# A Mamba-2 and mixture-of-experts layer: weight layout in DRAM, order of transfers, and warm-up products

### Which function is being tuned?

```python
xn = layernorm(x)
# attention branch (s)
h  = rmsnorm(xn, ln1)
z, xBC, dt = split(h @ in_proj.T)            # 2048, 2176, 32 columns
xBC = silu(causal_conv4(xBC) + conv_b)       # x, B, C
dt = softplus(dt + dt_bias); A = -exp(A_log)
h_t = exp(A*dt) * h_{t-1} + dt * x_t * B_t   # per head
y   = C_t . h_t + D * x_t
a   = rmsnorm(y * silu(z), mnorm) @ out_proj.T
x1  = xn + a
s   = x1 + (silu(gate) * up) @ mlp_out.T     # gate, up = rmsnorm(x1, ln2) @ mlp_in.T
# expert branch (g)
g   = silu(top2_experts(xn) + shared_expert(xn))
out = x + s * g
```

### Which lines change?

Every weight tensor that is loaded in parts is laid out in DRAM so that each part is one gapless block (on the host, before the launch); the bytes of each transfer and their place in SBUF are the same. `load_wz(1)` moves ahead of the decays' broadcasts and `load_gu(2)` behind the first three of them. The warm-up products are 13 instead of 10 and read the language's constant tensor instead of a tile that VectorE fills; the tile `decay_t` gets a place of its own.

```diff
-WARM = (10, 2)
+WARM = (13, 2)
...
-        warm = sb("warm", [P, 512], BF16)
-        decay_t = warm[0:HEADS, :].bitcast(F32).rearrange("h (s t) -> h s t", s=2)
+        decay_t = sb("decay_t", [HEADS, 2, P])
...
-                sp.dma_start(wx_sb[:, cols], wx[:, cols]).then_inc(loaded_wx[n], 16)
+                sp.dma_start(wx_sb[:, cols], wx[P * cols.start:P * cols.stop].rearrange("(p n) -> p n", p=P)).then_inc(loaded_wx[n], 16)
-                sp.dma_start(wz_sb[:, :, cols], wz[:, :, cols]).then_inc(loaded_wz[half], 16)
+                sp.dma_start(wz_sb[:, :, cols], wz[half]).then_inc(loaded_wz[half], 16)
-                sp.dma_start(wgu_sb[:, n, :], wgu[:, n]).then_inc(loaded_gu[n], 16)
+                sp.dma_start(wgu_sb[:, n, :], wgu[n]).then_inc(loaded_gu[n], 16)
...   # wo, mi and x in the same way
             load_gu(0)
             load_gu(3)
+            load_wz(1)
+            load_decays(0)
+            load_carried()
             load_gu(2)
-            load_decays(0)
-            load_wz(1)
-            load_carried()
             load_decays(1)
             load_wo(0)
...
-                made(dve.memset(warm[:], 1.0), "warm_ready")
...
             def open_clock_gate(n):
+                some = nc.const_aps.tensor(1.0, [P, 512], BF16)
                 for _ in range(n):
-                    pe.matmul(bank[7][:, :], warm[:, 0:P], warm[:], start=True, stop=True)
-
-            reached(pe, "warm_ready")
+                    pe.matmul(bank[7][:, :], some[:, 0:P], some, start=True, stop=True)
+
             open_clock_gate(WARM[0])
```

More of the change, by code:

```diff
@@ L196, in build @@
         stored = sem("stored")
-        names = ("warm_ready", "power_ready", "ones_ready", "stats_step", "var_ready", "rstd_ready", "normed",
+        names = ("power_ready", "ones_ready", "stats_step", "var_ready", "rstd_ready", "normed",
                  "xnT_ready", "first_zeroed", "exp_a_ready", "neg_ready", "e_ready", "u_ready", "ln_ready",
@@ L287, in load_wo @@
                 tiles = slice(half * CT // 2, (half + 1) * CT // 2)
-                sp.dma_start(wo_sb[:, tiles, :], wo[:, tiles]).then_inc(loaded_wo[half], 16)
+                sp.dma_start(wo_sb[:, tiles, :], wo[half]).then_inc(loaded_wo[half], 16)
             def load_wd():
@@ L293, in load_mi @@
             def load_mi(n):
-                sp.dma_start(mi_sb[:, n, :], mi[:, n]).then_inc(loaded_mi[n], 16)
+                sp.dma_start(mi_sb[:, n, :], mi[n]).then_inc(loaded_mi[n], 16)
             def load_mo():
@@ L299, in load_mo @@
                 sp.dma_start(mo_sb, mo).then_inc(loaded_mo, 16)
-            sp.dma_start(x_sb[:, PRE, :], x[:, PRE, :]).then_inc(loaded_x[PRE], 16)
+            sp.dma_start(x_sb[:, PRE, :], x[PRE]).then_inc(loaded_x[PRE], 16)
             sp.dma_start(pack_a[:], pack_a_in).then_inc(loaded_a, 16)
@@ L713, in begin @@
             def begin():
-                act.dma_start(x_sb[:, OWN, :], x[:, OWN, :]).then_inc(loaded_x[OWN], 16)
+                act.dma_start(x_sb[:, OWN, :], x[OWN]).then_inc(loaded_x[OWN], 16)
                 act.dma_start(pack_b[:], pack_b_in).then_inc(loaded_b, 16)
@@ L1214 @@
     down_rows = np.concatenate([a["L0_ffn_exp_wd"].transpose(0, 2, 1).reshape(NE * FF, HID), a["L0_ffn_shared_wd"].T])
-    gu = np.stack([gate_rows, up_rows]).reshape(2, NBLK, BLK, KH, P).transpose(4, 1, 0, 3, 2).reshape(P, NBLK, GUB)
-    mlp = a["L0_attn_mlp_in_w"].reshape(2, MBLK, 512, KH, P).transpose(4, 1, 0, 3, 2).reshape(P, MBLK, MIB)
+    gu = np.stack([gate_rows, up_rows]).reshape(2, NBLK, BLK, KH, P).transpose(1, 4, 0, 3, 2).reshape(NBLK, P, GUB)
+    mlp = a["L0_attn_mlp_in_w"].reshape(2, MBLK, 512, KH, P).transpose(1, 4, 0, 3, 2).reshape(MBLK, P, MIB)
     after = np.arange(P)[:, None] > np.arange(P)[None, :]
@@ L1237, in pack, with halves @@
         return np.concatenate([cols[n].reshape(P, c) for n, c in parts], 1)
+    def halves(w):
+        return np.stack(np.split(w, 2, 2 if w.shape[1] == KH else 1))
     shared = {
-        "wx": np.concatenate([units[u].reshape(P, -1) for u in X_ORDER], 1),
+        "wx": np.concatenate([np.concatenate([units[u].reshape(P, -1) for u in c], 1).ravel() for c in WX_CHUNKS]),
         "wgu": gu,
-        "wz": rows(proj[:DIN].T, KH),
+        "wz": halves(rows(proj[:DIN].T, KH)),
         "wd": rows(np.pad(down_rows, ((0, FT * P - FFALL), (0, 0))), FT),
-        "wo": rows(a["L0_attn_out_proj_w"].T, CT),
+        "wo": halves(rows(a["L0_attn_out_proj_w"].T, CT)),
         "mi": mlp,
@@ L1256 @@
         before = x[b, half - 1] if half else np.zeros((P, HID), f32)
-        own = {"x": np.ascontiguousarray(np.stack([before, x[b, half]], 1))}
+        own = {"x": np.ascontiguousarray(np.stack([before, x[b, half]]))}
         feeds.append({f"in_{n}": w for n, w in (own | shared | {"pack_c": packs_c[half]}).items()})
```

### What did one profiled run look like?

One profiled execution on the slowest core, in us unless ns is written; L12 is line 12 of the kernel. 1 busy time (PEld: TensorE's weight loads), 2 busy tenths in 40 slices (PEclk: granted clock), 3 DMA queues, 4 the chain that ended last, 5 costly groups with the idle time before them and its releaser, 6 DMA issues.

```text
span 91.9 us, 1496 instructions; the slowest of 8 cores (85.1 to 91.9 us)
## 1 busy us (share of the span) xinstructions
PE 85.8 (93%) x489; PEld 69.3 (75%) x489; DVE 54.3 (59%) x129; ACT 49.8 (54%) x116; POOL 34.7 (38%) x33
## 2 busy tenths in 40 slices
PE   3969999999979999999998999999999999999970
PEld 1317987888738987896995698967888988887960
DVE  2263100199991998899409999997073039942331
ACT  2202200477159999983990499545994079225310
POOL 0050000000005055566700999999965200643300
PEclk9999999999999999999999999999999999999999
DMA  1969999999510998999989999989992000000001
GB/s 14 293 154 237 334 349 360 303 322 327 211 57 11 293 225 273 205 178 193 164 289 412 415 365 317 318 294 360 432 392 111 0 0 0 0 0 0 7 0 57
DMA packets 4406, 19.00 MB, mean 207 GB/s; under 512 B 496, under 2 KB 1456, under 8 KB 3248
## 3 DMA queue, kind: packets, MB, share of 16 engines
q1 hardware_dynamic: 4016, 18.64, 66.6%
q10 hardware_dynamic: 384, 0.28, 0.9%
HBM read 18.75 MB, written 0.16 MB: 206 GB/s over the span
## 4 chain that ended last, share of the span: by engine, by line
PE 63%; DMA 25%; DVE 4%; SPq 3%; issue 1%; POOL 1%; ACT 0%; ACTq 0%; DVEq 0%
DMA cp<-decay_rows 19%; PE bank L961 14%; PE bank L1054 8%; PE bank L1078 7%; PE bank L997 5%; PE bank L1035 4%; PE bank L1095 4%; DMA x_sb<-in_x 4%; PE bank L1114 3%; DMA decay_rows<-warm 2%; PE bank L1025 2%; PE bank L1098 2%; SPq L283 2%; PE bank L987 2%; PE bank L1009 2%; PE bank L949 2%
## 5 line engine op out<-in xcount | busy, mean ns | idle before, releaser
L864 POOL TENSOR_TENSOR acc<-acc,last_tap 128x506 f32<-128x506 f32 x6 | 7.6, 1261 | 32.2 <-DVE acc L345 32.2
L345 DVE SCALAR_TENSOR_TENSOR acc<-bank,pack_b,acc 128x255 f32<-128x255 f32 (+2 forms) x36 | 15.0, 473 | 7.8 <-ACT acc L658 7.0
L961 PE MATMUL bank<-xrT,wx_sb 128*128 128x256 f32 x68 | 18.4, 433 | 0.0
L961 PEld LDWEIGHTS bank<-xrT,wx_sb 128*128 128x128 f32 x68 | 14.8, 222 | 2.6
L997 PE MATMUL bank<-wgu_sb,xr 128*128 128x352 f32 x40 | 13.0, 464 | 0.5 <-ACT carry L750 0.5
L658 ACT ACTIVATE acc<-bank,pack_b 128x256 f32<-128x256 f32 x16 | 8.9, 567 | 6.5 <-PE bank L961 6.4
L869 POOL TENSOR_TENSOR m<-m,s_own 128x512 f32<-128x512 f32 x8 | 10.1, 1272 | 1.6 <-DVE m L361 1.0
L997 PEld LDWEIGHTS bank<-wgu_sb,xr 128*128 128x128 f32 x40 | 7.1, 190 | 4.4 <-ACT carry L750 1.1
L361 DVE TENSOR_TENSOR_SCAN m<-m,bank 128x512 f32<-128x512 f32 x8 | 9.5, 1206 | 0.0
L987 PEld LDWEIGHTS bank<-xrT,wz_sb 128*128 128x128 f32 x64 | 7.6, 192 | 0.3
L987 PE MATMUL bank<-xrT,wz_sb 128*128 128x128 f32 x64 | 7.8, 275 | 0.0
(11 more groups left out here) (127 smaller groups left out, 135.6 us busy)
## 6 DMA issues: line engine op xcount, KB each, us to landing
wgu_sb<-in_wgu SPq DMA_DIRECT2D x5, 704.0 KB, 17.3
wz_sb<-in_wz SPq DMA_DIRECT2D x2, 1024.0 KB, 14.0
m<-decay_rows SPq DMA_DIRECT2D x2, 1024.0 KB, 13.7
wo_sb<-in_wo SPq DMA_DIRECT2D x2, 1024.0 KB, 22.8
mi_sb<-in_mi SPq DMA_DIRECT2D x2, 1024.0 KB, 32.2
wd_sb<-in_wd SPq DMA_DIRECT2D x1, 1792.0 KB, 29.8
wx_sb<-in_wx SPq DMA_DIRECT2D x3, 512.0 KB, 9.7
cp<-decay_rows SPq DMA_DIRECT2D x2, 512.0 KB, 16.2
```

What stands on the lines that cost most here:

```text
L345: ins = dve.scalar_tensor_tensor(a, pb[:, jj * SEQ:jj * SEQ + SEQ - s], conv_w[:, tile, TAPS - 1 - s:TAPS - s], a, ALU.mult, ALU.add)
L864: made(pool.tensor_tensor(place, place, last_tap_place(unit)[:, :, TAPS - 1:SEQ], ALU.add), "last_tap_ready")
L961: ins = pe.matmul(pb[:, jj * SEQ:jj * SEQ + SEQ], w[:, k, jj * P:jj * P + P], xrT[:, k, :], start=(k == 0), stop=(k == KH - 1))
```

### What were the times without the change?

| what | value |
|---|---|
| time, median of 3 executions | 93.81 us (92.52 to 93.89) |
| span of the profiled execution, core 7, the slowest | 91.9 us |
| spans of the 8 cores | 85.1 to 91.9 us |
| busy: TensorE, VectorE, ScalarE, GpSimd | 93%, 59%, 54%, 38% of the span |
| chain that ended last | PE 63%, DMA 25%, of which `cp<-decay_rows` 19% |
| that transfer in the chain, from its issue to its landing | 17.48 us |
| x for the first transposes lands on core 7 | at 4.03 us |
| transposes of x begin on core 7, on core 5 | at 6.69 us, at 5.77 us |
| granted clock on core 3 from 44 to 52 us | 0.79 |
| the expert block behind the wait for `cp` on core 3 (line 997, 8 products) | 4.06 us in the chain, 2.37 us on core 7 |
| `gate_z(2)` waits for z's second half | 0.6 us on core 3, 1.2 us on core 0 |
| packets: all, under 2 KB | 4406, 1456 |

### Faster or slower?

Change in run time: -5.4%.

The changed kernel takes 88.18 us (median of 6 executions, 87.96 to 88.78) against 93.62 us for the kernel before (6 executions, 92.52 to 93.89): a ratio of 0.946, 95% interval 0.940 to 0.951. In the profiled execution the slowest core spans 86.5 us, and its own measured time is 88.78 us. Ratios compare undisturbed executions alone; medians and ranges are of all.

The account below looks back on a forecast made before the run. TensorE was taken to bound the kernel, busy for 93% of the slowest core's span; cores 3 and 7 each falling to 87.0 us, plus 1.9 us to measured time, gave 88.9 us, with gapless tenths 88.7 us, range 86.8 to 92.2.

Parts of the forecast that it names:

- the slowest core sets the time and that cores 3 and 7 must both come down near core 5's 85.1 us: Across identical cores ending between 85.1 and 91.9 us: the last sets the time; cores 3 and 7 lag core 5.
- The sum: Slowest core's span near 87.0 us plus 1.9 us between span and measured time: 88.9 us, gapless reads perhaps some tenths more.
- the order removes core 3's wait of 2.6 us and the 1.5 us of lower clock behind it: TensorE on core 3: `cp` lands 3 us or more earlier and both terms go, 91.1 - 4.1 = 87.0 us.
- the gapless reads give some tenths: Weight reads from DRAM: gapless blocks may give some tenths of a us beyond the 88.9 us.
- core 7's late clock is half of what bounds the kernel and that the warm-up removes it: Core 7's half-rate start: thirteen earlier warm-up products remove 3.0 + 1.9 us, leaving about 87.0 us.
- The strongest way to the other side: Broadcasts themselves need 17.5 us, third expert block's weights land 3 us late: 96 us; slower by over 2% given 0.05.

### Why was the prediction right?

The forecast was 88.7 us (range 86.8 to 92.2) against 93.81 us before; measured were 88.18 us. The main cause of the gain is the transport of the decays. In the kernel before, the broadcast `cp` landed after its use on the slow cores: core 3 waited 2.55 us for it, and the expert products behind the wait took 4.23 us instead of 2.53 us at a lower granted clock. With the change it landed at 36.0 us instead of 45.73 us, ahead of its use at 39.48 us, and core 3 went from 91.1 to 85.7 us. Both the order of the transfers and the layout are needed. On a chip where the kernel before took 92.75 us, the changed kernel took 90.4 us with the old order put back alone (waits for `cp` of 1.0 to 1.4 us on five cores) and 89.82 us with the old layout put back alone (no wait for `cp`), against 88.13 us with only the warm-up put back. The new warm-up alone, with the old order and layout, left the kernel before where it was (ratio 1.002).

**That the slowest core sets the time and that cores 3 and 7 must both come down near core 5's 85.1 us** held: all eight cores now end between 85.2 and 86.5 us. The sum gave the slowest 87.0 us, and it took 1.9 us between span and measured time. In the profiled execution these were 86.5 and 2.3 us. The two misses nearly cancel, so part of the closeness of the number is luck.

**That the order removes core 3's wait of 2.6 us and the 1.5 us of lower clock behind it** held: with the old layout put back and the new order kept, no core waited for `cp`. The step was under-sized. The lower clock had cost 1.70 us, and the broadcast was to land 3 us or more earlier and came 9.7 us earlier. Nor did the sum have the wait for z's second half, which the old order puts behind the same wait for the decays: 0.6 us on core 3 and 1.2 us on core 0 of the kernel before, and 3.3 us on the slowest core when the new warm-up was added alone. It also went. Core 3 was put at 87.0 us and ended at 85.7 us.

**That the gapless reads give some tenths** is the term that was mis-sized. They are worth 1.6 us with the new order in place (89.82 against 88.18 us). With the old layout and the new order the cores took in 305 GB/s from 8 to 22 us instead of 326 GB/s. The issue of the decays' second write then held ScalarE for up to 1.87 us instead of 0.60 us, `carry` came late behind it, and TensorE waited up to 1.6 us for it, where it waits 0.3 us in the changed kernel. The forecast had not seen this wait. It needs both causes: with the old layout and the old order the issue took 0.60 us. When `carry` was computed ahead of the writes the wait went on every core, but the kernel still took 89.44 us, with up to 1.1 us of waiting for the first weights of x. How the 1.6 us divide between the two was not settled.

**That core 7's late clock is half of what bounds the kernel and that the warm-up removes it** failed as an account of the gain. The reading of the 44 products was right: core 7 took 12.73 us where 9.74 us is the full rate, and in the changed kernel it took 9.74 us and ended at 85.5 us. But it was one core of one execution. That its ten opening products took 4.45 us was no sign of it: four other cores show the same 4.45 us and ran their 44 products in 9.74 us or less. The median of the kernel before was set by cores that wait for the decays' broadcasts: the old warm-up put back into the changed kernel gave 88.13 us, and the new warm-up put into the kernel before gave no gain. The granted clocks point the same way. In 16 of 20 further executions of the kernel before, the slowest core's mean is 0.963 to 0.982, as it is on core 3 (0.981), whose clock fell behind its wait; core 7 reads 1.000. Had the warm-up been the only change, this step would have promised a gain where the ratio was 1.002. Its weight did not move the forecast only because core 3 had been put at 87.0 us too, and that is luck.

What the warm-up may do is guard. With ten products in the changed kernel one core ended 5 us late (91.0 us) in one of four executions, which has no profile; with thirteen none did in six. That is too few to say that thirteen are safer than ten. With seven products all cores start late and the kernel takes 92.44 us, 4.3 us more, so a late clock has its price; ten products already avoid it in the median.

In the Trainium skill, the page "TensorE: Matmul & The Clock Gate", section "Part 1: The HAM clock gate (the "warmup" mystery)", says that the point at which the clock rises varies from run to run of the same kernel. The traces show the like across the cores of one execution: in the kernel before, the same ten products took from 3.65 to 4.45 us on different cores.

**The strongest way to the other side** was that the third expert block's weights would land about 3 us late behind the broadcasts. They landed at 44.0 us on core 2, and the expert products began 0.35 us late, at 44.10 us; no other core shows such a gap. What grew instead is the decays' way to DRAM, 7.38 us on core 2 where core 3 before had 5.58 us, and the wait of 2.79 us for `m` behind it.

The Trainium skill's page "DMA: Bandwidth & Descriptors", section "Issuing engines are not separate DMA queues", says that transfers started by different engines run on the same 16 DMA engines and interleave. The traces agree: a 16 KB write of the decays, issued by ScalarE, landed after 2.25 us on core 7 of the kernel before, where the weights had drained by then, and after 7.38 us on core 2 of the changed one, where z's second half was still on its way and landed at 27.8 us.

### What carries over to other kernels?

When identical cores end several us apart, compare the slow ones with the fastest one by one. They may be late for different reasons, and only the reason that is there in most executions moves the median; one late core in one profile is no measure of that. When a queue is issued in a fixed order and a broadcast in it waits for a computed value, put a bulk load that waits for nothing ahead of that wait, as far as it has drained by the time the value is ready, and put the loads that are needed late behind the broadcast. Here 1 MB of z's weights landed at 27.8 us and the decays at 27.6 us. Look at what stands behind a DMA issue on a computing engine: here the issue took up to 1.87 us, and once the small operation that frees a bank came before it, TensorE no longer waited for that operation.

### What did the runs show of the hardware?

- A long wait of TensorE can cost more than its length. Behind the 2.55 us on core 3 of the kernel before, the expert products took 1.70 us more, as the granted clock fell. It is no sharp rule: behind 2.81 us on core 4 of the same execution they kept their 2.53 us, as they did behind waits of 1.0 to 1.4 us with the old order put back. But a wait of 1.10 us for the first weights of x, in the run with `carry` moved and the old layout, was followed by 44 products in 11.42 instead of 9.74 us.
- An issue of a 16 KB write by ScalarE took from 0.60 to 1.87 us. It took over 1 us only where the old layout met the new order (with seven warm-up products one core took 0.96 us); that the fullness of the transfers' queue decides it is likely and was not measured by itself.
- From 8 to 22 us, with all eight cores loading, the cores took in 326 to 329 GB/s on average in the four profiled kernels with gapless blocks, and 305 to 319 GB/s in the four with strided rows.
- The cores of a neighbouring pair (0 and 1, 2 and 3, and so on) are seldom slow together. In 20 further executions of the kernel before, the faster core of a pair has a median span of 86.2 us and the slower one 90.2 us. In its profiled execution the second `cp` broadcast lands 17.5 or 17.6 us after its issue on one core of each pair and 12.6 to 14.1 us on the other. Why is not shown.
- The granted clock in the profile need not show a late start. It read 1.00 on cores whose first products ran at half rate; only the products' own durations told it.
